# Layer 0's expert slots in 72 packed groups of 256 instead of 40 fixed groups of 512

## The chip, the cores and the metric

One core of a Trainium2 chip runs the whole kernel. The metric is the device time of one execution in microseconds, the median of several runs.

## The reference

Two layers, each an attention block and a mixture of experts, on 16 sequences of 512 tokens of 128 channels, all in float32. Layer 0's attention has short convolutions, a delta rule in chunks of 32 tokens, two FIR filters of 7 and 31 taps over v, and a gate that mixes the branches. Layer 1's attention is a linear one with 16 heads. The change is in the experts of layer 0:

```python
logits = xf @ w_g.T                          # 8192 tokens, 8 experts
top_logits, top_idx = top_k(logits, 2)
router_probs = softmax(top_logits)
oh_t = one_hot(top_idx).transpose(1, 0, 2)   # all first choices, then all second ones
rank = cumsum(oh_t) - 1                      # place among those of the same expert
valid = rank < 2560                          # capacity: 1.25 * 8192 * 2 / 8
buf[top_idx, rank] += xf * valid             # (8, 2560, 128)
h = square(relu(buf @ c_fc))                 # (8, 2560, 512), c_fc is 128 x 512 for each expert
expert_out = h @ c_proj                      # (8, 2560, 128)
out = sum over the 2 choices of expert_out[top_idx, rank] * router_probs * valid
```

Layer 1's experts take one choice for each token, have biases and no capacity.

## The kernel before

The kernel is a row of phases with a barrier between each and the next. `phase_project` makes projections and logits of layer 0. `phase_route(layer=0)` turns the logits into slots and, beside it, runs the FIR filters. `phase_delta` runs the delta rule and, from GpSimd's queue, scatters the tokens' rows into `slots0` in device memory. `phase_experts(layer=0)` runs the experts and stores `rows0`. `phase_linear` gathers two rows of `rows0` for each token and runs layer 1's attention; `phase_route(layer=1)` and `phase_experts1` follow.

The route. SP loads constants (`tri`, `expert`, `starts`, and in layer 0 `group0`, the expert of each group, known in advance) and counts them on one semaphore, `const_in`. VectorE picks the best experts (`choose`), waits for TensorE's counts (`count`: products with a triangle and with ones), scans them to running counts, and works out each token's slot. In layer 0 an expert's slots begin at 2560 times its number. In layer 1 they are packed: VectorE rounds each count up to a multiple of 256, scans the sums (`ends`), and compares them with the start of each of 40 groups to get the group's expert (L1450 to L1463). In layer 0 TensorE runs 32 filter channels (`filter_channel`, L1375 and L1377): GpSimd copies a channel's filter into `diag` (L1329, four copies for each channel, two buffers), TensorE multiplies, ScalarE keeps the result (L1338). The two counts come after channels 4 and 8. Ahead of all this TensorE waits for `ones` and for all the constants:

```python
pe.wait_ge(ones_set, START + 1)
pe.wait_ge(const_in, START + CONSTS)
```

The experts of layer 0. There are G0 = 40 groups of GS = 512 slots, taken in turn by two buffers, b = 0 and 1. For each group SP issues four transfers: the up-weights (`load_up`, L1582, 256 KB), the rows (`load_rows`, L1574), the down-weights (`load_down`, L1593, 256 KB) and the store of the results (`store`, L1602), and for either weights it first reads the group's expert from `keep["group"]` (L1578). Its order over a turn is fixed: up-weights for the next use of buffer 1, then for each buffer rows two uses ahead, down-weights one ahead, and the store. TensorE's order is `up(g)` (four products of 128 x 128 by 128 x 512, each two instructions in the profile, L1717), `turn(g+1)` (transposes of the next rows, L1700), `down(g-1)` (16 products of 128 columns, each two instructions, L1728). ScalarE copies the transposed rows (L1638) and takes the relu (L1649), VectorE squares it (L1674) and evacuates the results (L1660). There is one `psT` and one `psH` for both buffers; an up-product waits until ScalarE has read the same bank of the group before. `phase_experts1` does the same in groups of 256 (up L1949, transposes L1938, down L1962), with rows gathered and results scattered by GpSimd and its loops written out; its SP queue has the transfers L1801, L1810, L1814 and L1818 for each group.

Of the kernel before, what the change touches and what calls it, by code (L numbers as in the profile page):

```python
# [8 lines left out]
I32 = mybir.dt.int32  # L9
# [20 lines left out]
G0 = E * CAP0 // GS  # L30
GS1 = 256
# [418 lines left out]
def phase_delta(nc, dram, keep):  # L450


    with ExitStack() as ctx:
# [14 lines left out]
        w_os = sb("w_os", [P, D])  # L468
# [407 lines left out]
        def _(dve):  # L876
# [205 lines left out]
            V.tensor_scalar(w_os[:], w_o[:], o_norm[:, 0:1], None, ALU.mult).then_inc(set_up, 1)  # L1082
# [13 lines left out]
        def _(pe):  # L1096
# [48 lines left out]
            def project(i, b):  # L1145
# [3 lines left out]
                for t in range(TILES):  # L1149
                    out = psA[b][:, TILES * t:TILES * (t + 1), 1]  # L1150
                    mm(out, mixT[b][:, bass.ts(t, P)], w_os[:], start=True, stop=False)
                    ins = mm(out, ident[:], xres[b][:, t, :].rearrange("p (c d) -> p c d", d=C),
                             start=False, stop=True)
# [71 lines left out]
def phase_route(nc, dram, keep, layer):  # L1225
# [3 lines left out]
    ROWS = GS if layer == 0 else GS1  # L1229
# [4 lines left out]
    with ExitStack() as ctx:  # L1234
# [10 lines left out]
        starts = sb("starts", [P, G0])  # L1245
# [16 lines left out]
        past = sb("past", [P, G0, E])  # L1262
        gidf = sb("gidf", [P, G0])
        if layer == 1:
            iota = sb("iota", [P, P])
# [10 lines left out]
            psI = ctx.enter_context(nc.psum_tensor("psI", [P, P], F32))  # L1276
# [15 lines left out]
        if layer == 1:  # L1292
            counted_up = sem("counted_up")
# [20 lines left out]
        CONSTS = 16 * (4 if layer == 0 else 3)  # L1314
# [42 lines left out]
        def _(pe):  # L1357
            pe.wait_ge(ones_set, START + 1)
            pe.wait_ge(const_in, START + CONSTS)
            def count(k):  # L1360
                pe.wait_ge(chosen, START + k + 1)
# [27 lines left out]
            if layer == 1:  # L1389
                nc.tensor.matmul(psI[:], ones[:], tri[:], start=True, stop=True).then_inc(counted_up, 1)  # L1390
# [9 lines left out]
        def _(dve):  # L1400
# [47 lines left out]
            if layer == 1:  # L1448

                own.link(V.tensor_scalar(padf[:], run[0][:, :, NT - 1], float(ROWS - 1), None, ALU.add))  # L1450
                own.link(V.tensor_copy(padi[:], padf[:]))
                shift = ROWS.bit_length() - 1
                own.link(V.tensor_scalar(padi[:], padi[:], shift, shift, ALU.arith_shift_right,
                                         ALU.logical_shift_left))
                own.link(V.tensor_copy(padf[:], padi[:]))
                own.link(V.tensor_tensor_scan(ends[:], ones[:, 0:E], padf[:], 0.0, ALU.mult, ALU.add))
                own.link(V.tensor_scalar(starts[:], starts[:], GS1 / GS, None, ALU.mult))
                own.link(V.tensor_tensor(past[:], starts[:].unsqueeze(2).to_broadcast([P, G0, E]),
                                         ends[:].unsqueeze(1).to_broadcast([P, G0, E]), ALU.is_ge))
                own.link(V.tensor_reduce(gidf[:], past[:], AX_X, ALU.add))  # L1460
                own.link(V.tensor_scalar(gidf[:], gidf[:], float(E - 1), None, ALU.min))
                own.link(V.tensor_copy(keep["group"][:], gidf[:]))
                own.link(V.tensor_tensor(ends[:], ends[:], padf[:], ALU.subtract))  # L1463
                begins = ends
            else:
                own.link(V.tensor_scalar(ends[:], expert[:], float(CAP0), None, ALU.mult))
                begins = ends
# [54 lines left out]
def phase_experts(nc, dram, keep, layer):  # L1522


    G = G0 if layer == 0 else G1
    with ExitStack() as ctx:
# [7 lines left out]
        rows = sb2("rows", [P, GS // P, D])  # L1534
        rowsT = sb2("rowsT", [P, GS])
# [4 lines left out]
        relu = sb2("relu", [P, FT, GS])  # L1540
        hid = sb2("ehid", [P, FT, GS])
        outs = sb2("outs", [P, GS // P, D])
        psT = ctx.enter_context(nc.psum_tensor(f"psXT_l{layer}", [P, GS], F32))
        psH = ctx.enter_context(nc.psum_tensor(f"psEH_l{layer}", [P, FT, GS], F32))
        psY = [ctx.enter_context(nc.psum_tensor(f"psY{b}_l{layer}", [P, GS // P, D], F32)) for b in range(2)]
# [20 lines left out]
        def _(sp):  # L1566
            slots = dram[f"slots{layer}"].rearrange("(g t p) d -> g p t d", p=P, t=GS // P)
            done = dram[f"rows{layer}"].rearrange("(g t p) d -> g p t d", p=P, t=GS // P)
# [64 lines left out]
        def _(act):  # L1633
            with act.Fori(0, G // 2) as i:
                for b in range(2):
                    act.wait_ge(rowsT_made[b], START + i + 1)
                    act.wait_ge(up_made[b], START + FT * i)
                    nc.scalar.copy(rowsT[b][:], psT[:]).then_inc(rowsT_ready[b], 1)  # L1638
# [16 lines left out]
        def _(dve):  # L1655
            def evacuate(b, c):
                dve.wait_ge(down_made[b], START + c + 1)
                dve.wait_ge(outs_stored[b], START + 16 * c)
                if layer == 0:
                    ins = nc.vector.tensor_copy(outs[b][:], psY[b][:])  # L1660
                else:
                    dve.wait_ge(b_down_in[b], START + 16 * (c + 1))
                    ins = nc.vector.tensor_tensor(outs[b][:], psY[b][:], b_down[b][:].unsqueeze(1).to_broadcast(
                        [P, GS // P, D]), ALU.add)
# [27 lines left out]
        def _(pe):  # L1692
            mm = nc.tensor.matmul

            def turn(b, c):
# [3 lines left out]
                for t in range(GS // P):  # L1699
# [19 lines left out]
            def down(b, c):  # L1719
# [6 lines left out]
                for t in range(GS // P):  # L1726
# [275 lines left out]
def phase_linear(nc, dram, keep):  # L2002
# [11 lines left out]
    with ExitStack() as ctx:  # L2014
# [137 lines left out]
        def _(pool):  # L2152
            own = Chain(pool, pool_own)

            def gather(n):
# [3 lines left out]
                for t in range(TILES):  # L2159
                    for k in range(2):  # L2160
                        at = keep["slot"][:, n * TILES + t, 2 + k:3 + k]
                        pool.indirect_dma_start(  # L2162
                            out=got[k][n % 2][:, t, :], out_offset=None, in_=dram["rows0"][:, :],
                            in_offset=bass.IndirectOffsetOnAxis(ap=at, axis=0),
                            bounds_check=G0 * GS - 1, oob_is_err=False).then_inc(gathered[n % 2], 16)
# [394 lines left out]
```

## Time and profile before

| what | value |
|---|---|
| median of 3 runs | 1888.32 us (1887.4 to 1901.66) |
| profiled execution | 1877.36 us |
| its span, first to last instruction | 1875.4 us |
| mean granted clock of TensorE | 0.884 of 2.4 GHz |
| busy: TensorE, VectorE, ScalarE, GpSimd | 77%, 61%, 45%, 42% |
| layer 0's filters (slices 6 and 7 of 40) | 254.9 to 318 us |
| layer 0's experts | 960 to 1270 us |
| layer 1's route | 1605 to 1653 us |
| layer 1's experts | 1656 to the end |

Times in a trace count from the span's start. PE is TensorE, PEld its weight loads, DVE VectorE, ACT ScalarE, POOL GpSimd, SPq SyncE's queue. In a row, `out<-in` are the tiles, xN is the number of instructions, and [x <-y] says how long the engine had been idle and what ended that. A name ending in `_l` is a tile of layer 0's experts or of a route, one in `_x` a tile of layer 1's experts.

### The profile page before, as it was taken

Reading aid. Unit: us, or ns where it says so; the run is one execution under the profiler, and the core shown is the slowest. Engines: PE = TensorE matmul, PEld = TensorE weight load, DVE = VectorE, ACT = ScalarE, POOL = GpSimd, SP = SyncE. Lnnn points to the kernel's source line nnn. Section 1 sums busy time; section 2 is a strip of 40 time slices with the busy share of each in tenths; the row PEclk is TensorE's granted clock in tenths of the full one; section 3 lists DMA queues with packets and bytes.
Section 4 is the critical chain, followed back from the end, with each engine's and each line's share of the span. In section 5 each row is a group of like instructions: output and inputs, shape, how many; then the busy total and the mean of one; then the engine's idle time right before and its main releaser. Section 6 shows DMA issues by size and latency. Waiting matters only on the chain. (4 is left out here: it accounts for less than half of the span.)

```text
span 1875.4 us, 52076 instructions
## 1 busy us (share of the span) xinstructions
PE 1438.7 (77%) x21086; PEld 1171.2 (62%) x21086; DVE 1152.8 (61%) x2078; ACT 835.7 (45%) x1355; POOL 790.5 (42%) x779
## 2 busy tenths in 40 slices
PE   5767767587778877785159999992999999378775
PEld 2333346476777766774137777771888898267665
DVE  5777723445686787786744444442899998734332
ACT  4665634454553554452223343332767674222221
POOL 1221145553655845753400000006777770057776
PEclk9888879789888888887669999996999999689998
DMA  4443310342044134222334444432222320047674
GB/s 147 168 165 142 152 48 20 90 108 78 26 113 130 59 102 128 65 62 78 91 86 142 138 145 136 144 112 74 76 76 71 83 64 27 8 139 206 183 186 110
DMA packets 273510, 195.80 MB, mean 104 GB/s; under 512 B 89099, under 2 KB 243724, under 8 KB 269856
## 3 DMA queue, kind: packets, MB, share of 16 engines
q1 hardware_dynamic: 257280, 150.94, 28.1%
q0 software_dynamic: 16032, 41.98, 7.4%
q8 instruction: 153, 2.51, 0.5%
q14 instruction: 45, 0.37, 0.1%
HBM read 113.16 MB, written 68.16 MB: 97 GB/s over the span
## 5 line engine op out<-in xcount | busy, mean ns | idle before, releaser
L1120 PE MATMUL psA<-arows,pair_p 64*64 64x64 f32 (+1 forms) x5120 | 203.4, 243 | 28.3 <-ACT arows L775 13.8
L1120 PEld LDWEIGHTS psA<-arows,pair_p 64*64 64x64 f32 x5120 | 193.7, 160 | 39.1 <-issue 36.5
L2162 POOL DMA_INDIRECT got<-scratch_rows,slot x128 | 169.4, 1324 | 37.6 <-issue 37.3
L1649 ACT ACTIVATE relu_l<-psEH_l 128x512 f32<-128x512 f32 x160 | 95.5, 597 | 180.5 <-PE psEH_l L1717 180.5
L1674 DVE TENSOR_TENSOR ehid_l<-relu_l 128x512 f32<-128x512 f32 x160 | 110.6, 691 | 70.6 <-ACT relu_l L1649 68.5
L764 ACT ACTIVATE pair_p<-powT,side 128x512 f32<-128x512 f32 x160 | 106.6, 714 | 103.5 <-DVE powT L926 87.4
L1728 PE MATMUL psY_l<-w_down_l,ehid_l 128*128 128x128 f32 x1280 | 149.3, 275 | 0.0
L1717 PE MATMUL psEH_l<-rowsT_l,w_up_l 128*128 128x512 f32 x320 | 146.9, 602 | 1.7 <-ACT rowsT_l L1638 1.7
L1728 PEld LDWEIGHTS psY_l<-w_down_l,ehid_l 128*128 128x128 f32 x1280 | 146.1, 192 | 0.5 <-issue 0.5
L705 POOL DMA_INDIRECT scratch_slots<-xnr,slot x128 | 124.8, 975 | 37.0 <-issue 36.2
L2179 POOL MEMSET neg_half<- 128x4 f32 x1 | 0.1, 106 | 332.4 <-POOLq L95 332.4
L1839 POOL DMA_INDIRECT rows_x<-scratch_slots,from x80 | 82.1, 1026 | 75.2 <-POOLq L95 51.1
L298 DVE SCALAR_TENSOR_TENSOR conv<-psQKV,taps,conv 128x511 f32<-128x511 f32 (+2 forms) x144 | 95.9, 740 | 20.7 <-ACT conv L376 20.7
L1186 PE MATMUL psS<-imq,state 32*32 32x64 f32 x1920 | 61.2, 245 | 56.4 <-DVE state L944 48.0
L694 POOL TENSOR_TENSOR cen<-branch,nmean 128x2048 f32<-128x2048 f32 x16 | 58.3, 3642 | 95.7 <-DVE mixT L1013 84.5
L1717 PEld LDWEIGHTS psEH_l<-rowsT_l,w_up_l 128*128 128x128 f32 x320 | 58.8, 194 | 61.4 <-issue 59.1
L251 POOL COPY v_all<-head 128x512 f32<-128x512 f32 x16 | 16.9, 1054 | 188.4 <-DVE head L319 188.4
L1660 DVE COPY outs_l<-psY_l 128x512 f32<-128x512 f32 x40 | 27.7, 692 | 109.2 <-PE psY_l L1728 109.2
L1848 POOL DMA_INDIRECT out_dram<-outs_x,to x80 | 80.9, 1011 | 24.4 <-issue 21.9
L1870 ACT COPY rowsT_x<-psT_x 128x256 f32<-128x256 f32 x40 | 14.9, 372 | 152.7 <-PE psT_x L1938 150.9
L1186 PEld LDWEIGHTS psS<-imq,state 32*32 32x32 f32 x1920 | 40.3, 118 | 67.9 <-issue 62.9
L1962 PE MATMUL psY_x<-w_down_x,hid_x 128*128 128x128 f32 x640 | 82.2, 285 | 0.0
(260 smaller groups left out, 3558.2 us busy)
## 6 DMA issues: line engine op xcount, KB each, us to landing
scratch_head<-head SPq DMA_DIRECT2D x16, 1024.0 KB, 3.9
head_t<-scratch_head SPq DMA_DIRECT2D x16, 768.0 KB, 5.0
scratch_slots<-zeros POOLq DMA_DIRECT2D x10, 1024.0 KB, 4.3
rows_l<-scratch_slots SPq DMA_DIRECT2D x40, 256.0 KB, 3.0
w_up_l<-in_w_fc SPq DMA_DIRECT2D x40, 256.0 KB, 2.7
w_down_l<-in_w_down SPq DMA_DIRECT2D x40, 256.0 KB, 2.9
scratch_rows<-outs_l SPq DMA_DIRECT2D x40, 256.0 KB, 2.8
w_up_x<-in_w_fc SPq DMA_DIRECT2D x40, 256.0 KB
```

The costliest lines, as they stand in the source:

```text
L298: last[j] = own.step(nc.vector.scalar_tensor_tensor(out=conv[b][:, j, lag:LEN], in0=psQKV[:, j, 0:LEN - lag], scalar=taps[:, j, TAPS - 1 - ...
L705: pool.indirect_dma_start(out=dram["slots0"][:, :], out_offset=bass.IndirectOffsetOnAxis(ap=keep["slot"][:, tile, k:k + 1], axis=0), in_=x ...
L764: ins = A.activation(out[:, :, k], block, ACT.Copy, scale=side[:, k:k + 1])
L1120: ins = mm(psA[b][half(s), u, part], left[half(s), u].rearrange("p k d -> p (k d)"), right[half(s), u, part], start=True, stop=True)
L1186: ins = mm(psS[quad(q), b, u], state[quad(q), b, u % 2], imq[b][quad(q), u], start=False, stop=True, skip_group_check=True)
L1649: nc.scalar.activation(relu[b][:, m], psH[:, m], ACT.Relu).then_inc(relu_ready[b], 1)
L1674: nc.vector.tensor_tensor(hid[b][:, m], relu[b][:, m], relu[b][:, m], ALU.mult).then_inc(hid_dve[b], 1)
L1717: mm(psH[:, m], w_up[b][:, bass.ts(m, P)], rowsT[b][:], start=True, stop=True).then_inc(up_made[b], 1)
L1728: ins = mm(psY[b][:, t], hid[b][:, m, bass.ts(t, P)], w_down[b][:, m], start=(m == 0), stop=(m == FT - 1))
L1839: pool.indirect_dma_start(out=rows[b][:, t].rearrange("p k d -> p (k d)"), out_offset=None, in_=both_rows(dram)[:, :], in_offset=bass.Indi ...
L1962: ins = mm(psY[b][:, bass.ts(t, P)], hid[b][:, m, bass.ts(t, P)], w_down[b][:, m], start=(m == 0), stop=(m == FT - 1))
L2162: pool.indirect_dma_start(out=got[k][n % 2][:, t, :], out_offset=None, in_=dram["rows0"][:, :], in_offset=bass.IndirectOffsetOnAxis(ap=at, ...
```

## The change

Layer 0's slots are packed as layer 1's are. VectorE works out in both layers where each expert's slots begin and which expert a group has; in layer 0 the count is first cut to the capacity. The group's number comes from a scan over ones (`iota`) in place of the constant `starts` and, in layer 1, of a product by TensorE. Layer 0's experts run N0 = 2 * 8192 / 256 + 8 = 72 groups of 256 slots. The PSUM tiles keep one bank for each of the four up-products. SP loads two constants in a route instead of four (layer 0) or three (layer 1), and TensorE waits for them inside `count`, not ahead of the filters. `w_o` is scaled in place. The gathers read the first 72 * 256 rows of `rows0`. The zeroing of `slots0` and its scatters are as before.

```diff
+GS0 = 256
+N0 = 2 * NTOK // GS0 + E
...
-            consts = [(tri, "tri"), (expert, "expert"), (starts, "starts")]
-            if layer == 0:
-                consts.append((keep["group"], "group0"))
+            consts = [(tri, "tri"), (expert, "expert")]
...
         @block.tensor
         def _(pe):
-            pe.wait_ge(ones_set, START + 1)
-            pe.wait_ge(const_in, START + CONSTS)
             def count(k):
+                pe.wait_ge(ones_set, START + 1)
+                pe.wait_ge(const_in, START + CONSTS)
                 pe.wait_ge(chosen, START + k + 1)
...
             if layer == 1:
-                nc.tensor.matmul(psI[:], ones[:], tri[:], start=True, stop=True).then_inc(counted_up, 1)
...
-            if layer == 1:
-
+            own.link(V.tensor_tensor_scan(iota[:], ones[:], ones[:], -1.0, ALU.mult, ALU.add))
+            if layer == 0:
+                own.link(V.tensor_scalar(padf[:], run[1][:, :, NT - 1], float(CAP0), float(ROWS - 1), ALU.min, ALU.add))
+            else:
                 own.link(V.tensor_scalar(padf[:], run[0][:, :, NT - 1], float(ROWS - 1), None, ALU.add))
...
+            own.link(V.tensor_copy(padi[:], padf[:]))
+            shift = ROWS.bit_length() - 1
+            own.link(V.tensor_scalar(padi[:], padi[:], shift, shift, ALU.arith_shift_right, ALU.logical_shift_left))
+            own.link(V.tensor_copy(padf[:], padi[:]))
+            own.link(V.tensor_tensor_scan(ends[:], ones[:, 0:E], padf[:], 0.0, ALU.mult, ALU.add))
+            own.link(V.tensor_scalar(starts[:], iota[:, 0:GROUPS], float(ROWS), None, ALU.mult))
+            own.link(V.tensor_tensor(past[:], starts[:].unsqueeze(2).to_broadcast([P, GROUPS, E]),
+                                     ends[:].unsqueeze(1).to_broadcast([P, GROUPS, E]), ALU.is_ge))
+            own.link(V.tensor_reduce(gidf[:], past[:], AX_X, ALU.add))
+            own.link(V.tensor_scalar(gidf[:], gidf[:], float(E - 1), None, ALU.min))
+            own.link(V.tensor_copy(keep["group"][:, 0:GROUPS], gidf[:]))
+            own.link(V.tensor_tensor(ends[:], ends[:], padf[:], ALU.subtract))
+            begins = ends
-            else:
-                own.link(V.tensor_scalar(ends[:], expert[:], float(CAP0), None, ALU.mult))
-                begins = ends
...
-                dve.wait_ge(counted_up, START + 1)
-                n = own.step(V.tensor_scalar(iota[:], psI[:], -1.0, None, ALU.add))
...
-    G = G0 if layer == 0 else G1
+    G = N0
...
-        psT = ctx.enter_context(nc.psum_tensor(f"psXT_l{layer}", [P, GS], F32))
-        psH = ctx.enter_context(nc.psum_tensor(f"psEH_l{layer}", [P, FT, GS], F32))
+        psT = ctx.enter_context(nc.psum_tensor(f"psXT_l{layer}", [P, 512], F32))
+        psH = ctx.enter_context(nc.psum_tensor(f"psEH_l{layer}", [P, FT, 512], F32))[:, :, 0:GS0]
...
-            slots = dram[f"slots{layer}"].rearrange("(g t p) d -> g p t d", p=P, t=GS // P)
+            slots = dram[f"slots{layer}"][0:N0 * GS0].rearrange("(g t p) d -> g p t d", p=P, t=GS0 // P)
...
-                for t in range(GS // P):
+                for t in range(GS0 // P):
                     ins = nc.tensor.transpose(psT[:, bass.ts(t, P)], rows[b][:, t, :], ident[:])
```

## Rows read from the trace of the kernel before

**Rows 1.** The page's 40 slices, busy tenths of TensorE.

```profile
PE   5767767587778877785159999992999999378775
```

**Rows 2.** Windows: length, busy PE, PEld, DVE, ACT, POOL (instructions), clock, DMA share, GB/s.

```profile
960.00:980.00 20.00, 15.57 (x61) 9.35 (x62) 5.53 (x8) 6.34 (x11) 0.00 (x0) 0.75 0.50 143
...
1060.00:1140.00 80.00, 80.00 (x470) 58.42 (x469) 36.90 (x54) 30.60 (x54) 0.00 (x0) 1.00 0.49 144
```

**Rows 3.** Timeline of TensorE, groups of 512, layer 0's experts (start, length).

```profile
1061.88 3.60 PE L1717 MATMUL psEH_l<-rowsT_l,w_up_l 128*128 128x512 f32 x8
...
1065.75 3.74 PE L1728 MATMUL psY_l<-w_down_l,ehid_l 128*128 128x128 f32 x32
...
1069.33 3.60 PE L1717 MATMUL psEH_l<-rowsT_l,w_up_l 128*128 128x512 f32 x8
```

**Rows 4.** Timeline of TensorE, groups of 256, layer 1's experts.

```profile
1667.30 1.99 PE L1949 MATMUL psH_x<-rowsT_x,w_up_x 128*128 128x256 f32 x8 [0.46 <-ACT rowsT_x L1870]
...
1697.85 1.89 PE L1949 MATMUL psH_x<-rowsT_x,w_up_x 128*128 128x256 f32 x8
...
1699.80 1.95 PE L1962 MATMUL psY_x<-w_down_x,hid_x 128*128 128x128 f32 x16
1701.58 1.89 PE L1949 MATMUL psH_x<-rowsT_x,w_up_x 128*128 128x256 f32 x8
```

**Rows 5.** Groups of instructions, layer 0's experts (busy us, mean ns | idle before).

```profile
L1674 DVE TENSOR_TENSOR ehid_l<-relu_l 128x512 f32<-128x512 f32 x160 | 110.6, 691 | 70.6 <-ACT relu_l L1649 68.5
L1649 ACT ACTIVATE relu_l<-psEH_l 128x512 f32<-128x512 f32 x160 | 95.5, 597 | 180.5 <-PE psEH_l L1717 180.5
...
L1660 DVE COPY outs_l<-psY_l 128x512 f32<-128x512 f32 x38 | 26.3, 692 | 104.0 <-PE psY_l L1728 104.0
```

**Rows 6.** SP's waits over ten groups, 1060.0 to 1134.5 (total us, times, longest).

```profile
SPq L1578 <- PE psEH_l L1717: 18.7, 10, 2.0
SPq L1593 <- PE psY_l L1728: 16.1, 10, 1.7
SPq L1602 <- DVE outs_l L1660: 2.4, 10, 0.3
```

**Rows 7.** Timeline of SP's queue, layer 1's experts.

```profile
1685.71 0.33 SPq L1801 DMA_DIRECT2D w_up_x<-in_w_fc  x1
...
1689.04 0.33 SPq L1801 DMA_DIRECT2D w_up_x<-in_w_fc  x1
```

**Rows 8.** The page's DMA issues (KB each, median us from issue to landing).

```profile
w_up_l<-in_w_fc SPq DMA_DIRECT2D x40, 256.0 KB, 2.7
...
scratch_rows<-outs_l SPq DMA_DIRECT2D x40, 256.0 KB, 2.8
```

**Rows 9.** One line's instructions: the store's issues (ns min/median/max).

```profile
L1602 SPq DMA_DIRECT2D scratch_rows<-outs_l x40: 372/396/1042, 981.2 to 1267.0; - x40
```

**Rows 10.** Busy time by windows, layer 1's experts.

```profile
1687.00:1702.00 15.00, 15.00 (x105) 13.91 (x104) 7.29 (x21) 4.84 (x12) 11.65 (x12) 1.00 0.80 223
1702.00:1800.00 98.00, 73.40 (x467) 64.03 (x466) 34.36 (x90) 20.02 (x54) 75.45 (x75) 0.97 0.70 185
```

**Rows 11.** Timeline at the start of layer 0's filters.

```profile
252.82 2.60 POOL L1329 COPY diag_l<-toep 32x128 f32<-32x128 f32 x8
...
254.95 1.19 PE L1375 MATMUL psF<-v_all,diag_l 128*128 128x256 f32 x2 [14.77 <-DMA group<-in_group]
```

**Rows 12.** Busy time by windows, the filters' end and layer 1's group table.

```profile
301.50:317.00 15.50, 15.50 (x75) 13.21 (x73) 0.00 (x0) 9.39 (x9) 9.39 (x33) 1.00 0.00 1
...
1617.13:1620.06 2.93, 0.00 (x0) 0.00 (x0) 2.55 (x12) 0.00 (x0) 0.00 (x0) 0.77 0.00 0
```

**Rows 13.** Timeline of layer 1's route.

```profile
1605.72 0.42 SPq L1312 DMA_DIRECT2D starts_l<-in_starts  x1
1607.71 0.17 DVE L1422 TENSOR_SCALAR desc_l<-expert_l 128x8 f32<-128x8 f32 x1 [6.66 <-DMA starts_l<-in_starts]
...
1625.21 0.29 DVE L1491 TENSOR_SCALAR iota_l<-psI 128x128 f32<-128x128 f32 x1
```

More of the change, by code:

```diff
@@ L467, in phase_delta @@
         w_o = sb("w_o", [P, D])
-        w_os = sb("w_os", [P, D])
         o_norm = sb("o_norm", [P, 1])
@@ L1150, in project @@
                     out = psA[b][:, TILES * t:TILES * (t + 1), 1]
-                    mm(out, mixT[b][:, bass.ts(t, P)], w_os[:], start=True, stop=False)
+                    mm(out, mixT[b][:, bass.ts(t, P)], w_o[:], start=True, stop=False)
                     ins = mm(out, ident[:], xres[b][:, t, :].rearrange("p (c d) -> p c d", d=C),
@@ L1228, in phase_route @@
     K = 2 if layer == 0 else 1
-    ROWS = GS if layer == 0 else GS1
+    ROWS = GS0 if layer == 0 else GS1
+    GROUPS = N0 if layer == 0 else G1
     PART = 16
@@ L1244, in phase_route @@
         desc = sb("desc", [P, E])
-        starts = sb("starts", [P, G0])
+        starts = sb("starts", [P, GROUPS])
+        iota = sb("iota", [P, P])
         best = [sb(f"best{k}", [P, NT]) for k in range(2)]
@@ L1533, in phase_experts @@
         ident = keep["ident"]
-        rows = sb2("rows", [P, GS // P, D])
-        rowsT = sb2("rowsT", [P, GS])
+        rows = sb2("rows", [P, GS0 // P, D])
+        rowsT = sb2("rowsT", [P, GS0])
         w_up = sb2("w_up", [P, FF])
@@ L1539, in phase_experts @@
         b_down = sb2("b_down", [P, D])
-        relu = sb2("relu", [P, FT, GS])
-        hid = sb2("ehid", [P, FT, GS])
-        outs = sb2("outs", [P, GS // P, D])
-        psT = ctx.enter_context(nc.psum_tensor(f"psXT_l{layer}", [P, GS], F32))
-        psH = ctx.enter_context(nc.psum_tensor(f"psEH_l{layer}", [P, FT, GS], F32))
-        psY = [ctx.enter_context(nc.psum_tensor(f"psY{b}_l{layer}", [P, GS // P, D], F32)) for b in range(2)]
+        relu = sb2("relu", [P, FT, GS0])
+        hid = sb2("ehid", [P, FT, GS0])
+        outs = sb2("outs", [P, GS0 // P, D])
+        psT = ctx.enter_context(nc.psum_tensor(f"psXT_l{layer}", [P, 512], F32))
+        psH = ctx.enter_context(nc.psum_tensor(f"psEH_l{layer}", [P, FT, 512], F32))[:, :, 0:GS0]
+        psY = [ctx.enter_context(nc.psum_tensor(f"psY{b}_l{layer}", [P, 4, D], F32))[:, 0:GS0 // P] for b in range(2)]
         rows_in = sem2("rows_in")
@@ L1566, in _ @@
         def _(sp):
-            slots = dram[f"slots{layer}"].rearrange("(g t p) d -> g p t d", p=P, t=GS // P)
-            done = dram[f"rows{layer}"].rearrange("(g t p) d -> g p t d", p=P, t=GS // P)
+            slots = dram[f"slots{layer}"][0:N0 * GS0].rearrange("(g t p) d -> g p t d", p=P, t=GS0 // P)
+            done = dram[f"rows{layer}"][0:N0 * GS0].rearrange("(g t p) d -> g p t d", p=P, t=GS0 // P)
             def load_rows(b, c):
@@ L1637, in _ @@
                     act.wait_ge(up_made[b], START + FT * i)
-                    nc.scalar.copy(rowsT[b][:], psT[:]).then_inc(rowsT_ready[b], 1)
+                    nc.scalar.copy(rowsT[b][:], psT[:, 0:GS0]).then_inc(rowsT_ready[b], 1)
                     if layer == 1:
@@ L1725, in down @@
                 pe.wait_ge(outs_ready[b], START + c)
-                for t in range(GS // P):
+                for t in range(GS0 // P):
                     for m in range(FT):
@@ L2469, in build @@
             "prob": ctx.enter_context(nc.sbuf_tensor("prob", [P, NT, 2], F32)),
-            "group": ctx.enter_context(nc.sbuf_tensor("group", [P, G0], I32)),
+            "group": ctx.enter_context(nc.sbuf_tensor("group", [P, N0], I32)),
             "toep_in": ctx.enter_context(nc.semaphore("toep_in")),
```

33 lines of the change are left out of this document (8 added, 25 removed).

## Prediction

> **What bounds the kernel now.** I read the page's 40 slices (46.9 us each) first: TensorE is at 90% or more in slices 22 to 27, the stretch of layer 0's experts, and in slices 29 to 34, layer 1's attention [rows 1]. Everything in the change that is large falls into the first of these. The busy time by windows shows that stretch from 980 us on with TensorE busy 80.00 of 80.00 us at a granted clock of 1.00, while VectorE has 37, ScalarE 31 and the DMA engines a share of 0.49 at 144 GB/s; in its first 20 us the clock is 0.75 [rows 2]. The timeline of one group of 512 shows why: the eight up-products of one group start at 1061.88, the 32 down-products of the one before (behind the four transposes of the next) at 1065.75, and the next eight up-products at 1069.33, with no gap [rows 3]. So a group costs 3.87 + 3.58 = 7.45 us of TensorE, and 40 groups 298 us. TensorE ends last here; what stands behind it is the sum for the change.
>
> **The change, part by part.**
>
> Packing. Before, 8 experts have 5 groups of 512 each, 20,480 slots in all, filled or not. After, each expert's slots begin where the rounded count of the one before ends, and 72 groups of 256 are run, 18,432 slots, 0.90 of the work in columns. The trace of before has a group of exactly this shape, in layer 1's experts: eight up-products of 256 columns, two transposes, sixteen down-products, in the same order. There up-products start at 1697.85, down-products (behind the transposes) at 1699.80 and the next up-products at 1701.58: 1.95 + 1.78 = 3.73 us [rows 4]. That is half of 7.45, so nothing fixed appears on TensorE when the group is halved. Over the nine groups from 1667.30 to 1701.58 the mean is 34.28 / 9 = 3.81 us [rows 4], with other engines and transfers a little less regular. I take 3.76, near the lower end, since layer 0's stretch has no gathers in it: 72 x 3.76 = 270.7 us against 298, **27.3 us less**. The ends are 72 x 3.73 = 268.6 (29.4 less) and 72 x 3.81 = 274.3 (23.7 less). What could break the 3.76 is one of the covers below.
>
> VectorE and ScalarE. Per group of 512 ScalarE runs four relus of 597 ns and a copy of as many elements, VectorE four squares of 691 and an evacuation of 692 [rows 5]: 3.0 and 3.5 us of 7.45. If nothing but half the columns were saved, with up to 0.2 us fixed in each of the ten instructions, a group of 256 costs ScalarE at most 2.0 and VectorE at most 2.2 us, of 3.76. The order leaves room too: down-products of a group come a whole turn after its up-products, and the copy of the transposed rows has the 1.8 us of down-products ahead of it. Cost nothing; without this cover each would cost its own excess times 72.
>
> SP's queue. This is the thin cover. Per group it issues four transfers and reads the expert's number twice, and this count is now paid 72 times instead of 40. In ten groups (74.5 us) SP waited 18.7 + 16.1 + 2.4 = 37.2 us [rows 6], so it was occupied for 37.3 us, 3.73 us a group. That is the same as TensorE's 3.73. It is an upper bound, because part of each wait's wake-up is counted with the work. The nearest row of SP with no wait is in layer 1's experts, where one group's four transfers and two reads go by in 3.33 us (up-weights issued at 1685.71 and 1689.04) [rows 7], without a loop's address arithmetic. Between 3.33 and 3.73 I take 3.6: SP just keeps up. Its transfers are two groups ahead: up-weights are issued about 1 us after the up-products that free the buffer end, and are wanted a turn and 2 us later; with 2.7 us to landing [rows 8] there are about 1.6 us to spare, so single delays don't reach TensorE. A delay that does: one store issue took 1042 ns where the median is 396 [rows 9]. Lower bound of this term 0, upper bound, if SP runs at 3.73 plus such delays in every second group (0.32), 4.05 a group: 72 x 4.05 = 291.6, 20.9 us lost of the 27.3.
>
> DMA. A group now moves 512 KB of weights, 128 KB in and 128 KB out per 3.76 us, 209 GB/s against 1 MB per 7.45 us. In layer 1's experts, with TensorE busy 15.00 of 15.00 us in groups of 256, the engines moved 223 GB/s at a share of 0.80 [rows 10]; so the rate has been had with TensorE full. Cost 0, or a longer landing, which the 1.6 us above must hold. The Trainium skill ("DMA: Bandwidth & Descriptors", Anatomy of one DMA) puts a transfer at a fixed 2.0 us and the rest by size; by it a transfer of 128 KB is an estimated 2.3 us instead of 2.6, so halving the rows halves neither latency nor issue. The trace has 2.8 us for the store of 256 KB [rows 8]; no row has a 128 KB one, and the sum would change by 0.3 us at the last store.
>
> Start and end of the stage. The last evacuation is about half of 692 ns, the first copy of transposed rows halves too, and the first rows and last store are half as large: 0.9 us less, between 0 and 1.5. The stretch at the lower clock lasts as long as before.
>
> Filters. Layer 0's route ends on TensorE's 32 filter channels: after 301.50 VectorE is idle while TensorE stays full [rows 12]. They start at 254.95, released by the landing of the last of four constants [rows 11]; but GpSimd's eight copies run from 252.82 for 2.60 us, so the first channel's four end at 254.12 [rows 11]. Without the constants the filters start up to 0.8 us earlier, less a wake-up: **0.7 us less**, between 0 and 0.9. The eleven new small steps and the counting row on VectorE are what layer 1 has in 2.93 us for 40 groups [rows 12]; for 72 groups under 4.5 us with the counting row. They fit in the 15.5 us between VectorE's end and the filters' end. They could slow GpSimd's copies, the only visible tie: 0 to 0.5 us, I take 0. The two constants fewer on SP are off every path there.
>
> Layer 1's route. VectorE starts at 1607.71 when the third constant lands; each issue keeps SP 0.42 us and a little more, so 0.5 less [rows 13]. The counting row moves from a PSUM read of 0.29 us [rows 13] to a scan of the same width on the same engine: within 0.2 us. TensorE's counting product stood beside VectorE's work. **0.4 us less**, between 0 and 0.6.
>
> The in-place scaling of w_o, the gathers' new bounds and the smaller tiles issue the same instructions: 0.
>
> **Sum.** 27.3 + 0.9 + 0.7 + 0.4 = 29.3 us less. The profiled execution took 1877.36 us (span 1875.4 and 2.0 around it), which gives 1848.1. The median of the runs shown is 1888.32, 11 us above it; the same difference gives **1859.0**.
>
> **The rivals.**
> First, SP's queue or the landings become the bound of the expert stage, without gaps that cost the clock. For: 3.73 against 3.73. Against: 3.33 in layer 1. At 3.9 to 4.05 a group the stage is 281 to 292 us, the gain 8 to 19 us with the rest, time about 1869 to 1880. This is also how it looks if the packing doesn't do what it says, that is if a group costs a fixed time: the gain is gone at 298 / 72 = 4.14 us a group.
> Second, slower: SP's issue of the store is held up, each time as in the one row of 1042 ns [rows 9], because the DMA engines are fuller. Then a group is 3.73 + 0.65 = 4.38 us, 72 of them 315 us, 17 more than before, less 2 elsewhere: 1903. It decides above 4.14. Against: at a share of 0.80 SP still turned in 3.33 us [rows 7, 10].
> Third, TensorE waits for weights in each turn and its clock falls between its two levels. At 1.2 GHz a group is 7.5 us; half of the turns there make 72 x 5.6 = 403, so about 1993. In the trace the clock stayed at 0.97 from 1702 to 1800 with TensorE busy only 73.4 of 98 us in groups of 256 [rows 10], which speaks strongly against it. This is the Trainium skill's rule ("TensorE: Matmul & The Clock Gate", HAM oscillation) that a tile whose compute is shorter than the wait for the next weights leaves the array cold each time; by that rule a cover that is lost costs twice, and the trace so far disagrees for gaps of this length.
>
> **Chances.** Forecast (3.73 to 3.85 a group) 0.74; first rival 0.18, of which 0.06 still gains over 1% (before's 1888 less 19 is 1869.4); second 0.06; third 0.02. About 1% is what a measurement of this kernel can tell from no change. Faster by over 1%: 0.74 + 0.06 = 0.80; within 1%: 0.13, the rest of the first rival and a little of the second; slower: 0.07. The forecast's own bounds are 1854 to 1866 from the stage's ends, and runs of one kernel lie some us apart (1887.4 to 1901.66 of before). The range takes these and most of the first rival: 1847 to 1878.
>
> **What the changed profile would show.** Up-products of one group to those of the next: 3.73 to 3.85 us, TensorE without gaps, clock 1.00. SP's waits in ten groups shrink from 37 us to a few; if they are near 0 and TensorE waits for w_up or w_down, the first rival is there; if the store's issue has a median near 1 us, the second. DMA share near 0.7 at about 209 GB/s. The first filter starts about 2.5 us after the first constant's issue, at GpSimd's fourth copy; VectorE's part of the route ends well ahead of the filters. The forecast is wrong if the stage takes over 277 us, or if another stage, such as the gathers behind it, gives back what this one gains.

## The result and the profile after

The changed kernel takes 1875.62 us (median of 9 runs, 1868.66 to 1882.78), the kernel before 1888.5 (9 runs, 1885.26 to 1901.66): a ratio of 0.9925, interval 0.9899 to 0.995, or 12.9 us less. The forecast was 29.3 us less, so more than half of it is missing.

The two profiled executions can't be set against each other as wholes. That of the changed kernel took 1882.78 us, 7 above its median, that of before 1877.36, 11 below its median. Cut at the first instruction of each stage they are:

| stage | before, us | after, us | difference |
|---|---|---|---|
| projections | 251.6 | 250.0 | -1.6 |
| layer 0's route and filters | 71.6 | 70.8 | -0.8 |
| layer 0's delta rule | 636.8 | 654.4 | +17.6 |
| layer 0's experts | 312.4 | 297.7 | -14.7 |
| layer 1's attention | 332.4 | 337.0 | +4.6 |
| layer 1's route | 51.4 | 51.3 | -0.1 |
| layer 1's experts | 219.2 | 219.6 | +0.4 |

The stages that the change edits gave 14.7 + 0.8 + 0.1 = 15.6 us, inside the interval of the whole (9 to 19 us). It is much the same in two of the kernels below: with the store on another queue the edited stages give 28.2 us and the median 28.7, with SP's loop written out 28.8 and 27.0. So the other stages together add at most a few us. The delta rule is not edited but for one buffer, and its difference is looked at below. The question is why the expert stage gave 14.7 and not 28.

The busy time by windows of the kernel after, over layer 0's experts, answers to [rows 2] (length, busy time of TensorE, weight loads, VectorE, ScalarE, GpSimd, then clock, DMA share, GB/s):

```profile
1000.00:1240.00 240.00, 238.91 (x1595) 216.15 (x1594) 128.53 (x307) 113.08 (x307) 0.00 (x0) 1.00 0.71 200
```

TensorE looks 99.5% busy, but its matmuls' ends overlap the next ones' starts, so gaps of a few tenths don't show. The timeline of TensorE does show them. First a group near the start of the stage, then two from the middle, to be held against [rows 3, 4]:

```profile
1005.17 1.89 PE L1710 MATMUL psEH_l<-rowsT_l,w_up_l 128*128 128x256 f32 x8
1006.90 0.38 PE L1693 MATMUL psXT_l<-ident,rows_l 128*128 128x128 f32 x2
1007.12 1.95 PE L1721 MATMUL psY_l<-w_down_l,ehid_l 128*128 128x128 f32 x16
1008.91 1.46 PE L1710 MATMUL psEH_l<-rowsT_l,w_up_l 128*128 128x256 f32 x6
...
1090.67 1.89 PE L1710 MATMUL psEH_l<-rowsT_l,w_up_l 128*128 128x256 f32 x8
1092.40 0.38 PE L1693 MATMUL psXT_l<-ident,rows_l 128*128 128x128 f32 x2
1092.62 1.95 PE L1721 MATMUL psY_l<-w_down_l,ehid_l 128*128 128x128 f32 x16
1094.83 1.99 PE L1710 MATMUL psEH_l<-rowsT_l,w_up_l 128*128 128x256 f32 x8 [0.26 <-DMA w_up_l<-in_w_fc]
1096.65 0.38 PE L1693 MATMUL psXT_l<-ident,rows_l 128*128 128x128 f32 x2
1096.92 2.02 PE L1721 MATMUL psY_l<-w_down_l,ehid_l 128*128 128x128 f32 x16
1098.79 1.97 PE L1710 MATMUL psEH_l<-rowsT_l,w_up_l 128*128 128x256 f32 x8
```

The group at 1005.17 takes 3.74 us, just what layer 1's row gave. That lasts for the eight groups from 990.24 to 1020.11. From then on nearly all groups take 3.8 to 4.2 us, and at the five gaps of over 0.1 us before up-products the landing of up-weights is named. Weights can be late because they travel long or because they were sent late. SP's queue tells which:

```profile
1150.80 0.35 SPq L1575 DMA_DIRECT2D w_up_l<-in_w_fc  x1
1151.35 0.37 SPq L1567 DMA_DIRECT2D rows_l<-scratch_slots  x1
1152.48 0.37 SPq L1586 DMA_DIRECT2D w_down_l<-in_w_down  x1
1153.05 0.40 SPq L1595 DMA_DIRECT2D scratch_rows<-outs_l  x1
1154.99 0.35 SPq L1575 DMA_DIRECT2D w_up_l<-in_w_fc  x1
1155.62 0.38 SPq L1567 DMA_DIRECT2D rows_l<-scratch_slots  x1
1156.85 0.37 SPq L1586 DMA_DIRECT2D w_down_l<-in_w_down  x1
1157.43 0.40 SPq L1595 DMA_DIRECT2D scratch_rows<-outs_l  x1
1158.72 0.35 SPq L1575 DMA_DIRECT2D w_up_l<-in_w_fc  x1
```

Two groups take 7.92 us. The profile lists no wait of SP at all from 1100 to 1250, where the kernel before had 37.2 us of waits in 74.5 [rows 6], and in that stretch 38 stores go out 3.94 us apart. The steps between issues are: up-weights to rows 0.59 us, rows to down-weights 1.18, down-weights to store 0.57, store to up-weights 1.29 in one group and 1.8 to 2.0 in the other. The other is the one with the loop's branch back. One line's instructions show what stretches there, SP's read of the expert's number, in the kernel before (ten groups) and after:

```profile
L1578 SPq TENSOR_LOAD <-group x21: 263/272/286, 1059.8 to 1134.3; - x21
```

```profile
L1571 SPq TENSOR_LOAD <-group x76: 263/273/639, 1100.9 to 1248.7; - x76
```

The median is the same, the longest is 639 ns and not 286. The reads between two issues, one behind a store and the branch back (1145.5 to 1147.0) and the next one that is behind a store but not a branch (1149.9 to 1150.8), in the kernel after:

```profile
L1571 SPq TENSOR_LOAD <-group x1: 570/570/570, 1146.0 to 1146.0; - x1
```

```profile
L1571 SPq TENSOR_LOAD <-group x1: 274/274/274, 1150.1 to 1150.1; - x1
```

This is so in every pass: from 985 to 1250 us all 33 reads behind the branch took 423 to 639 ns, 533 on average, and of the other 99 reads one took over 300. The read is thus 0.26 us longer once in two groups, 0.13 us a group. The whole step with the branch is 0.64 us longer than the other (medians 1.93 and 1.29 us from 1100 to 1250); the rest of that is the branch and the registers set behind it. In this stage of the kernel before, which has the same branch, the longest from 985 to 1250 is 286 ns.

The transfers themselves hardly changed. The page's issues of the kernel after (KB, median us to landing), for [rows 8], and the store's line, for [rows 9]:

```profile
w_up_l<-in_w_fc SPq DMA_DIRECT2D x72, 256.0 KB, 2.8
w_down_l<-in_w_down SPq DMA_DIRECT2D x72, 256.0 KB, 3.1
...
rows_l<-scratch_slots SPq DMA_DIRECT2D x72, 128.0 KB, 2.5
```

```profile
L1595 SPq DMA_DIRECT2D scratch_rows<-outs_l x72: 372/395/509, 991.5 to 1266.4; - x72
DMA to landing us min/median/max: 1.8/2.9/3.5
```

Up-weights land 0.1 us later than before, and no issue of the store is held up. The prediction's estimate of 2.3 us for 128 KB took its figures from the Trainium skill ("DMA: Bandwidth & Descriptors", Anatomy of one DMA), where they are those of a transfer that GpSimd issues. SP issues these, and the estimate is not met: rows of half the size land in 2.5 us, where they took 3.0, and the store of half the size in 2.9, where it took 2.8.

The start of layer 0's filters answers to [rows 11]:

```profile
252.51 1.22 PE L1373 MATMUL psF<-v_all,diag_l 128*128 128x256 f32 x2 [13.97 <-POOL diag_l L1327]
```

The stage begins at 249.99, so the filters start 2.52 us into it, where before they started 3.3 us into it, and what releases them is GpSimd's copy. VectorE's part of the route ends at 303.0 us, the filters (ScalarE's last copy) at 315.8.

### The profile page after: what moved, and what is told of

The parts are those of the page before. It is cut to its first block and busy times, and to the rows that moved or that the text cites. A ratio compares the mean times of both kernels' runs of the same rounds, so it can differ in the third digit from the quotient of the medians.

```text
span 1880.8 us, 53935 instructions
## 1 busy us (share of the span) xinstructions
PE 1434.0 (76%) x21196; PEld 1216.9 (65%) x21196; DVE 1171.9 (62%) x2249; ACT 854.2 (45%) x1515; POOL 786.4 (42%) x779
## 5 line engine op out<-in xcount | busy, mean ns | idle before, releaser
L1121 PE MATMUL psA<-arows,pair_p 64*64 64x64 f32 (+1 forms) x5120 | 209.8, 247 | 26.8 <-ACT arows L776 11.5
L1121 PEld LDWEIGHTS psA<-arows,pair_p 64*64 64x64 f32 x5120 | 200.0, 165 | 38.0 <-issue 35.4
L2155 POOL DMA_INDIRECT got<-scratch_rows,slot x128 | 164.8, 1287 | 37.7 <-issue 37.4
L1642 ACT ACTIVATE relu_l<-psEH_l 128x256 f32<-128x256 f32 x288 | 110.2, 384 | 151.4 <-PE psEH_l L1710 143.1
L1667 DVE TENSOR_TENSOR ehid_l<-relu_l 128x256 f32<-128x256 f32 x288 | 120.6, 425 | 58.0 <-ACT relu_l L1642 56.9
L1710 PE MATMUL psEH_l<-rowsT_l,w_up_l 128*128 128x256 f32 x576 | 142.8, 392 | 3.5 <-DMA w_up_l<-in_w_fc 2.2
L1721 PE MATMUL psY_l<-w_down_l,ehid_l 128*128 128x128 f32 x1152 | 143.0, 277 | 0.2
L1721 PEld LDWEIGHTS psY_l<-w_down_l,ehid_l 128*128 128x128 f32 x1152 | 134.3, 192 | 4.5 <-issue 2.7
L1710 PEld LDWEIGHTS psEH_l<-rowsT_l,w_up_l 128*128 128x128 f32 x576 | 105.9, 194 | 19.7 <-issue 5.8
L1653 DVE COPY outs_l<-psY_l 128x256 f32<-128x256 f32 x72 | 30.6, 425 | 92.9 <-PE psY_l L1721 92.9
```

The costliest lines, as they stand in the source:

```text
L1121: ins = mm(psA[b][half(s), u, part], left[half(s), u].rearrange("p k d -> p (k d)"), right[half(s), u, part], start=True, stop=True)
L1642: nc.scalar.activation(relu[b][:, m], psH[:, m], ACT.Relu).then_inc(relu_ready[b], 1)
L1667: nc.vector.tensor_tensor(hid[b][:, m], relu[b][:, m], relu[b][:, m], ALU.mult).then_inc(hid_dve[b], 1)
L1710: mm(psH[:, m], w_up[b][:, bass.ts(m, P)], rowsT[b][:], start=True, stop=True).then_inc(up_made[b], 1)
L1721: ins = mm(psY[b][:, t], hid[b][:, m, bass.ts(t, P)], w_down[b][:, m], start=(m == 0), stop=(m == FT - 1))
L2155: pool.indirect_dma_start(out=got[k][n % 2][:, t, :], out_offset=None, in_=dram["rows0"][0:N0 * GS0, :], in_offset=bass.IndirectOffsetOnAx ...
```

## The experiments

Two theories had to be told apart. One: SP's queue, which issues four transfers and reads the expert's number twice for each group, takes 3.94 us a group and sets the pace. Its rival: the transfers do, at 200 GB/s and a share of 0.71. All kernels are edits of the changed kernel unless said otherwise. "Stage" is layer 0's experts, from SP's first issue to the next phase's first instruction; "pace" is the time from one group's up-products to the next one's in the middle of the stage. Ratios are to the kernel before.

**The store on another queue.** ScalarE's loop issues it behind the relus of the same buffer one turn later, from the second turn on, and SP no longer does (the removed line is SP's, the added ones ScalarE's, in its groups of turn `i`):

```diff
-                    store(b, c)
...
+            def store(b, c):
+                act.wait_ge(outs_ready[b], START + c + 1)
+                act.dma_start(done[bass.ds(2 * c + b, 1)].rearrange("a p t d -> p (a t) d"), outs[b][:]
+                              ).then_inc(outs_stored[b], 16)
...
+                    if stores:
+                        store(b, i - 1)
```

> The changed kernel with one edit: the store of layer 0's expert results is issued by ScalarE's queue instead of SP's. Theory (SP's queue sets the pace): in the changed kernel SP takes 3.94 us a group with hardly a wait; without the store's 0.57 us it takes 3.37, TensorE's 3.73 becomes the pace again, the stage from SP's first issue to the next phase falls from 297.7 to about 283 us and the whole by about 14, to 0.985 of the kernel before. Rival (the transfers: 200 GB/s, weights that land late): the traffic is the same, so the pace stays at 3.94 and the time at 0.9925.

Measured: 1860.94 us, ratio 0.9849 (0.9807 to 0.9891), stage 285.3 us, pace 3.73. The busy time by windows, and TensorE's timeline:

```profile
1000.00:1240.00 240.00, 240.00 (x1672) 223.65 (x1671) 135.34 (x323) 122.40 (x324) 0.00 (x0) 1.00 0.74 211
```

```profile
1103.60 1.89 PE L1722 MATMUL psEH_l<-rowsT_l,w_up_l 128*128 128x256 f32 x8
...
1105.55 1.95 PE L1733 MATMUL psY_l<-w_down_l,ehid_l 128*128 128x128 f32 x16
1107.34 1.89 PE L1722 MATMUL psEH_l<-rowsT_l,w_up_l 128*128 128x256 f32 x8
```

The traffic rose to 211 GB/s and the gaps went. SP waits for TensorE again (the list of SP's waits, 1000 to 1240):

```profile
SPq L1571 <- PE psEH_l L1722: 35.8, 64, 0.7
```

The transfers were not the bound. The gain agrees with what the Trainium skill says of a second queue ("Trainium Kernel Development and Optimization", Key Constraints): the DMA engines are shared, and only the sequencer's issue time is saved. Here that time was the bound, so it was worth 12 us (297.7 to 285.3).

**SP's loop written out.** The groups' numbers become constants, and there is no branch back:

```diff
-            with sp.Fori(0, LAST - 1) as i:
+            for i in range(LAST - 1):
                 turn(i, True)
```

> The changed kernel with SP's loop over layer 0's groups written out, so that there is no branch back and no address arithmetic; all other engines keep their loops. Theory (SP's queue): the branch back costs SP about 0.6 us in every second group and the arithmetic some 0.1 a group, so SP falls from 3.94 to 3.4 to 3.6 us, below TensorE's 3.73: stage about 283 us, total about 14 less than the changed kernel. Rival (the transfers): no difference.

Measured: 1862.65 us, ratio 0.9853 (0.9811 to 0.9895), stage 284.5 us, pace 3.73. SP's waits from 1100 to 1200 are 9.1 us over 27 groups, so SP is occupied for 3.37 to 3.40 us a group here, by 100 and by 27 x 3.73 us. Long reads have not gone with the branch: of 69 reads behind a store (985 to 1250), 32 take over 300 ns, up to 787, as this one (1124.5 to 1126.2):

```profile
L1571 SPq TENSOR_LOAD <-group x1: 768/768/768, 1125.0 to 1125.0; - x1
```

So the branch is not what makes a read long, or not alone; where the long reads stand is told in the last section. What the writing out saved is the branch and the registers, and that is enough for SP to catch up.

**Both.** ScalarE's queue issues the store, and SP's loop is written out.

> The changed kernel with both edits: the store issued by ScalarE's queue and SP's loop written out. Theory (SP's queue was the bound, TensorE is the next one): each edit alone already brought the pace to TensorE's 3.73, so both together bring nothing more: stage 284 to 286 us, total as with one edit, 0.985 of the kernel before. If some other cost in SP's queue still reached TensorE, the stage would be shorter than 284.

Measured: 1858.78 us, ratio 0.983 (0.98 to 0.986), stage 284.9 us, pace 3.73. SP is now far from the bound (27.1 us of waits in 100 us), and nothing more is gained, as expected: TensorE is the bound. This is the fastest of the kernels by its ratio, but its interval covers those of the two single edits.

**Half of the down-weights.** The loop's loads bring two of four slices; the other two stay from an earlier group, so the results are not the kernel's.

```diff
-                sp.dma_start(w_down[b][:], dram[f"w_down{layer}"][bass.ds(e, 1)].rearrange(
-                    "a (k p) d -> p (a k) d", p=P)).then_inc(down_in[b], 16)
+                part = slice(0, FT if isinstance(c, int) else FT // 2)
+                sp.dma_start(w_down[b][:, part], dram[f"w_down{layer}"][bass.ds(e, 1)].rearrange(
+                    "a (k p) d -> p (a k) d", p=P)[:, part]).then_inc(down_in[b], 16)
```

> The changed kernel, but after the first ones each load of down-weights in the loop brings only half of them (two of four slices), the other half being left from an earlier group; the computation is changed in that, the number of instructions is not. 128 KB a group less, 640 of 768 KB. Theory (SP's queue): pace and stage unchanged, 3.94 us and 297 to 299 us, with a lower DMA share. Rival (the transfers): the pace goes to TensorE's 3.73 and the stage to about 283 us.

Measured: stage 293.2 us, 4.5 less than the changed kernel's 297.7, 1874.01 us in one run. The windows of this kernel, then of the changed one:

```profile
1100.00:1250.00 150.00, 148.68 (x1007) 135.76 (x1006) 80.60 (x192) 70.81 (x192) 0.00 (x0) 1.00 0.57 169
```

```profile
1100.00:1250.00 150.00, 149.25 (x991) 134.51 (x990) 80.12 (x191) 70.56 (x191) 0.00 (x0) 1.00 0.71 200
```

A sixth of the traffic gone leaves the pace at 3.90 instead of 3.94, far from 3.73; the rival is out. But the expectation said unchanged, and 4.5 us is not that. Of these, 3.1 us lie between the up-products of the third and the last group, and 1.4 behind the last ones. The 3.1 go with SP's queue: the step from store to up-weights with the branch is 1.82 us in the median instead of 1.93 (1100 to 1250), the reads behind the branch take 448 ns on average instead of 533 (985 to 1250), and the longest 542 instead of 639:

```profile
L1571 SPq TENSOR_LOAD <-group x78: 263/273/542, 1099.8 to 1249.8; - x78
```

The shorter read alone gives 0.04 us a group, the whole difference in pace. That less traffic as such shortens it is not shown: with two turns a pass, below, the same reads took 437 ns on average at 206 GB/s. The 1.4 us at the end stay open.

**Two turns in each pass.** SP's loop takes four groups in a pass, so there are half as many branches back.

```diff
-            with sp.Fori(0, LAST - 1) as i:
-                turn(i, True)
+            with sp.Fori(0, (LAST - 1) // 2) as i:
+                turn(2 * i, True)
+                turn(2 * i + 1, True)
```

> The changed kernel with two turns (four groups) in one pass of SP's loop, 17 passes instead of 34. Theory: the branch back and the long read behind it cost SP 0.6 us in every second group of the changed kernel, 0.3 a group; in every fourth group they cost 0.15, so the pace is 3.79 us and the stage 287 to 289 us. If the address arithmetic were the cost and not the branch, the pace would stay at 3.94 here.

Measured: stage 286.6 us, pace 3.76, 1864.13 us in one run. Half of the branches back were worth 11.1 us of stage. The step from store to up-weights is still 1.84 to 1.92 us where the branch is, and at most 1.32 elsewhere. So the step with the branch in it is where SP lost what lifted it over TensorE. Branch, registers and the read behind them are not told apart by it. It did a little better than expected.

**One more read for each group.** 

```diff
             def store(b, c):
+                expert_of(b, c)
                 sp.wait_ge(outs_ready[b], START + c + 1)
```

> The changed kernel, in which SP reads the group's expert once more ahead of each store and does nothing with it; no transfer, wait or product is added. Theory (SP's queue sets the pace): a read costs SP about 0.55 us (rows to down-weights 1.18 us with one, up-weights to rows 0.59 without), so the pace goes from 3.94 to about 4.5 us, the stage from 297.7 to about 338, 40 us more, and the DMA share falls. Rival (transfers or TensorE): stage within 3 us of 297.7.

Measured: stage 334.3 us (36.6 more), pace 4.51, 1916.26 us in one run beside 1889.95 of the kernel before. TensorE's gaps now show in its busy time, and the share falls:

```profile
1100.00:1250.00 150.00, 132.89 (x863) 117.75 (x861) 69.47 (x166) 60.94 (x165) 0.00 (x0) 1.00 0.60 175
```

```profile
1150.87 1.97 PE L1711 MATMUL psEH_l<-rowsT_l,w_up_l 128*128 128x256 f32 x8 [0.22 <-issue]
...
1155.40 1.99 PE L1711 MATMUL psEH_l<-rowsT_l,w_up_l 128*128 128x256 f32 x8 [0.57 <-DMA w_up_l<-in_w_fc]
```

One idle read, with its check and register work 0.57 us of SP's queue and no transfer added, costs the kernel its whole gain and more. The clock stays at 1.00 with a gap of 0.15 to 0.96 us before the up-products of every group.

**The size without the packing.** 80 groups of 256, each expert's slots at its full 2560:

```diff
-N0 = 2 * NTOK // GS0 + E
+N0 = E * CAP0 // GS0
...
-                own.link(V.tensor_scalar(padf[:], run[1][:, :, NT - 1], float(CAP0), float(ROWS - 1), ALU.min, ALU.add))
+                own.link(V.tensor_scalar(padf[:], run[1][:, :, NT - 1], 0.0, float(CAP0), ALU.mult, ALU.add))
```

> The changed kernel without the packing: each expert's slots are 2560 again, run in 80 groups of 256. Theory (SP's queue): 80 x 3.94 + 14 of start and end = 329 us for the stage, 17 us more than the kernel before has with 40 groups of 512, although TensorE has the same columns to do; total some 16 us over the kernel before less the 1 us of the filters. If a group of 256 cost TensorE's 3.73 alone, the stage would be 312 and the total unchanged. The attention stage ahead, which lasted 636.8 us before and 654.4 after with the same instructions, gives one more sample with unpacked addresses: if the packed addresses of the scattered rows slow it, it is near 637 here; if it only follows the granted clock, it can be anywhere between.

Measured: stage 326.6 us, pace 3.93, 1907.65 us in one run. The stage is 14.2 us longer than with 40 groups of 512, for the same columns.

**The packing without the size.** `GS0 = 512`, which makes 40 groups.

> The changed kernel with groups of 512 instead of 256: packed slots, 16384 / 512 + 8 = 40 groups. Theory: packing alone gives nothing at this size, the expert stage is 312 us as before (40 x 7.45 and SP with waits to spare), total about 1 us below before; the attention stage gives a sample with packed addresses and 40 groups. Rival (the packed table and addresses cost something): over 313.

Measured: stage 312.2 us, 1879.65 us in one run. For the stage the packing alone gives nothing and the smaller group alone loses 14 us; only together do they save columns, 72 x 256 for 40 x 512.

**The filters' edit alone,** on the kernel before: the two waits moved into `count`.

> The kernel before with only the filters' edit: TensorE waits for ones and constants inside the counts. Theory: the stage from the route's first memset to the next phase falls from 71.6 to about 71.0 us; all four constants are still loaded. If the filters' start is given back later, it stays at 71.6. A further sample of the attention stage with the buffers and addresses of before.

Measured: the route's stage is 70.7 us, where the kernel before has 71.6 and, in a second profile, 71.5. That is a gain of 0.8 to 0.9 us. The kernels with the whole change have 70.1 to 70.8 us in this stage. The total, 1885.82 us in one run, says nothing at this size.

**A second profile of the kernel before.**

> The kernel before, unchanged, for a second profile. The attention stage of layer 0 lasted 636.8 us in the profile of before and 645.9 to 654.4 in five kernels that derive from the changed one, with the same 13440 instructions on TensorE. Theory (it varies with the granted clock from run to run, and the change has no part in it): this one is anywhere from 637 to 655, likely near 648, since the profiled run of before was 11 us under the median. Rival (the packed addresses or the shifted buffers slow it): near 637 again.

Measured: 1892.95 us, and 653.3 us for the delta rule. The same stretch of the kernel before in two profiles (each window is the whole stage, 13440 instructions of TensorE in both):

```profile
323.20:960.00 636.80, 433.47 (x13440) 402.13 (x13440) 423.13 (x650) 280.56 (x431) 331.63 (x246) 0.82 0.32 85
```

```profile
322.30:975.60 653.30, 445.31 (x13440) 413.25 (x13440) 426.90 (x650) 281.04 (x431) 331.32 (x246) 0.80 0.31 83
```

It varies by 16.5 us with no edit at all, at a mean clock of 0.82 and of 0.80. The kernels with the buffers and addresses of before had 636.8, 653.3 and 647.8 us, the packed groups of 512 had 641.5, the kernels with groups of 256 had 645.9 to 654.4. So the +17.6 in the first table is for the most part scatter. A share of it could be the change's: the three profiles of the old buffers and addresses have a mean of 646.0 us, the eight with groups of 256 one of 650.9, and samples so scattered don't decide on 5 us.

Layer 1's attention took 332.4 to 332.8 us in the kernels with groups of 512, in the unpacked one and in the one with the extra read, and 333.3 to 337.0 in the other six. It reads the same number of rows in all. The traces show a part of it: when TensorE has done 200 of the stage's 4000 products, the changed kernel is 2.8 of its 4.6 us behind (52.7 us into the stage for 49.9), and just before that the granted clock falls back to 0.50, for about 3 us in the kernel before (near 1312) and about 7 in the changed one (1316 to 1323), estimates from windows of 2 us. Why it falls for longer, no run tells.

## Why the prediction was wrong

What bounds the kernel: right. TensorE took 7.45 us a group of 512, and 3.73 a group of 256 in the eight groups from 990 us of the changed kernel, and from the fifth group on in the three kernels where SP was relieved or its loop written out. The covers of VectorE and ScalarE held too: 2.1 and 1.9 us a group after the change (128.53 and 113.08 of 240 us at 3.94 a group), at most 2.2 and 2.0 forecast.

The 27.3 us for the packing: this is the step that failed, in its choice of 3.76 us a group, with "SP just keeps up" at 3.6 as the cover. SP took 3.94. The stage missed its forecast by 13.5 us (14.7 measured for 27.3 + 0.9). With the first groups at 3.73 the mean from the third group to the last is 3.92 us; 72 x 3.92 is 282.0 us where 270.7 was taken, 11.3 more, and the other 2.2 are the start and end, below. The number 3.73 for SP had been read rightly as its occupied time, and then called an upper bound. It was no bound. Where SP goes through without a wait, the read behind the branch back took 0.26 us more, once in two groups: 0.13 of the 0.21 us a group between 3.73 and 3.94. The other 0.08 are not accounted for. In the kernel before SP waited for TensorE in every group, and this cost was not among its instructions. What makes the read long stays open, since the written-out loop has such reads too. The lower row, 3.33 us in layer 1, was from a queue written out. The written-out loop then measured 3.40, near it. Between 3.33 without a loop and 3.73 with one, the row nearest to the changed kernel was the one with the loop.

The first rival had the bound, SP's queue, and its time of 1869 to 1880 us holds; the sign that the prediction named for it, no waits of SP and TensorE waiting for up-weights, is what the trace shows. It was given 0.18. With 3.73 against 3.73 in the rows it should have been at least as likely as the forecast. That its price of 3.9 to 4.05 a group was met is in part luck: the upper end was built from store issues of 1042 ns, and the longest was 509; what came in their place was the read. The second rival (each store's issue held up) didn't happen, by the same number, nor did the third: the clock stayed at 1.00 even with a gap in every group. The Trainium skill's rule that the prediction names there ("TensorE: Matmul & The Clock Gate", HAM oscillation) is of products that take less time than the wait for what they need next. No run here meets that: with the extra read it was some 3.7 us of products and less than 1 of gap, and in [rows 10] TensorE was busy for 73.4 of 98 us. So these traces don't disagree with it, as the prediction says they do.

One working was off without effect: the 1.6 us to spare for the up-weights don't follow from their own terms, which give 3.76 + 2 - 1 - 2.7 = 2.1.

The small terms. Start and end were forecast 0.9 us shorter and came out longer. In the kernels with TensorE at its pace the stage is 284.5 to 285.3 us, and without 72 x 3.734 it leaves 15.7 to 16.5; the kernel before leaves 312.4 - 40 x 7.446 = 14.6. One part was said wrongly: the stretch at the lower clock did not last as long as before, but until 10 us into the stage in the kernel before and 13 in the changed one (clock 0.50 from 960 to 970, and from 975.2 to 988.2). That these kernels still meet the forecast's 312.4 - 28.2 = 284.2 is luck: the 1.9 us (72 x 0.026) that 3.76 put on top of TensorE's pace cancel most of that miss. Filters: 0.7 forecast, 0.8 measured, released as said by GpSimd's copies, VectorE's part hidden. Layer 1's route: 0.4 forecast, 0.1 measured, and over the kernels with the change it has 51.0 to 52.3 us, beside 51.2 to 51.4 without: no gain is seen. The scan for the counting row is a step in line of 0.42 us, where reading TensorE's product had been one of 0.29 [rows 13]:

```profile
1621.84 0.42 DVE L1445 TENSOR_TENSOR_SCAN iota_l<-ones_l 128x128 f32<-128x128 f32 x1
```

The DMA cover held: 211 GB/s with TensorE full. The transfer to the median held too: the profiled run of before lay 11 us under it because of the delta rule's stage, which had nothing to do with the change.

## What to carry to other kernels

When a tile is halved, count what is paid for each tile on every queue, the issuing one first, and set it against the new pace; where the two are as near as here (3.6 or 3.73 against 3.73), the queue is as likely the bound as the engine. Occupied time worked out from total less waits is not an upper bound on what a queue takes once it no longer waits: here it was 3.73 us a group and became 3.94. If a loop's queue is the bound, write its loop out or give one of its transfers to an idle engine's queue before anything else; here either was worth 12 to 13 us of the stage beyond the change itself.

## What the runs showed of the hardware

SP's read of a number from a table takes 268 to 273 ns in the median of layer 0's expert stage in every kernel. Some take far more, up to 787 ns in that stage. Over the stage from 985 us on, in the ten kernels whose stores SP issues, the time from the end of that issue to the start of the read tells nearly all of them:

| read starts after the store's issue | reads | over 300 ns |
|---|---|---|
| up to 0.3 us | 228 | 0 |
| 0.35 to 0.7 us | 200 | 185 |
| 1.4 us and more | 143 | 0 |

The kernel before has its reads in the first and last row, since SP waits for TensorE between store and read. In the changed kernel the branch puts every second one into the middle row (0.53 us instead of 0.21), and with the loop written out a short wait does the same. Neither the store nor the branch is needed for a long read: with the store on ScalarE's queue one read in each of the two kernels took over 300 ns (389 and 392), and in layer 1's experts, where SP stores nothing, 88 of 960 reads over all twelve kernels did, 3 of 80 in the kernel before (324 to 345). No run varied this time by itself, so the table shows where the long reads stand and not their cause.

A delay of SP reaches TensorE late: at 0.2 us a group lost, TensorE ran at its full pace for eight groups, then followed SP to the end.

The delta rule's stage, with the same instructions, took 636.8 to 654.4 us over twelve profiles of kernels that differ elsewhere; one profile is not enough to see a 1% edit there.
